# The corner table of a deformable convolution: 33 contiguous stores of 2 KB rows in place of 64 strided ones per image

**Profiler page.** The page is one execution under the profiler, slowest core; times in us unless marked ns, Lnnn a source line. Parts: engine busy times, 40 slices in busy tenths (PEclk is TensorE's granted clock), DMA queues, the critical chain, the costliest instruction groups (busy, mean ns, idle before and its releaser), DMA issues. The chain is left out here.

```text
span 7784.0 us, 89411 instructions
## 1 busy us (share of the span) xinstructions
PE 6026.0 (77%) x20859; PEld 3248.9 (42%) x20859; DVE 5308.9 (68%) x12723; ACT 3509.0 (45%) x7235; POOL 4103.9 (53%) x3869
## 2 busy tenths in 40 slices
PE   5999999999899999999876666766666666666432
PEld 2444444444388888888432232322223222232111
DVE  6999999999855556666456666666566665655556
ACT  5888888788755112222133333333333333333333
POOL 4999999999800001000045565555555555655663
PEclk9999999999999999999997887878788787888765
DMA  5444444444410000000356656566565656656557
GB/s 191 180 173 175 168 173 169 166 173 165 157 56 3 3 0 0 0 0 0 88 163 192 187 181 204 161 204 183 180 200 164 211 174 182 202 164 200 176 177 266
DMA packets 427178, 1130.57 MB, mean 145 GB/s; under 512 B 62564, under 2 KB 195058, under 8 KB 385650
## 3 DMA queue, kind: packets, MB, share of 16 engines
q0 software_dynamic: 187200, 629.56, 26.3%
q1 hardware_dynamic: 239544, 496.83, 18.4%
HBM read 997.68 MB, written 128.46 MB: 145 GB/s over the span
## 5 line engine op out<-in xcount | busy, mean ns | idle before, releaser
L1263 POOL DMA_INDIRECT d_ring<-corner_table,d_idx_now x2304 | 2206.8, 958 | 1698.3 <-issue 1031.5
L1460 PE MATMUL d_ps_s<-small,d_mix 128*128 128x128 f32 x2304 | 462.5, 335 | 1299.9 <-DVE d_mix L1636 818.9
L959 POOL TENSOR_TENSOR X<-X 128x512 f32<-128x512 f32 x1024 | 1288.8, 1275 | 172.5 <-DVE X L997 156.2
L1636 DVE SCALAR_TENSOR_TENSOR d_acc<-d_ring,d_w_now,d_mix 128x128 f32<-128x128 f32 x2304 | 661.0, 355 | 706.1 <-ACT d_mix L1310 383.5
L271 PE MATMUL prop_ps<-prop_parts,prop_w_hi 128*128 128x496 f32 (+2 forms) x4536 | 1142.3, 396 | 0.0
L997 DVE TENSOR_TENSOR_SCAN X<-X,m_pB 128x512 f32<-128x512 f32 x896 | 1133.5, 1270 | 0.0
L853 PE MATMUL m_pY<-X,small 128*128 128x512 f32 x2048 | 1040.5, 605 | 90.3 <-POOL X L959 90.0
L1460 PEld LDWEIGHTS d_ps_s<-small,d_mix 128*128 128x128 f32 x2304 | 306.9, 167 | 1789.1 <-issue 984.0
L1310 ACT ACTIVATE d_mix<-d_ring,d_w_now 128x128 f32<-128x128 f32 x2304 | 731.7, 389 | 702.9 <-DMA d_ring<-corner_table,d_idx_now 616.5
L271 PEld LDWEIGHTS prop_ps<-prop_parts,prop_w_hi 128*128 128x128 f32 x4536 | 818.2, 189 | 162.1
L1398 PE MATMUL d_ps_out<-d_samp,d_dcn_w 128*128 128x512 f32 x1152 | 785.8, 772 | 31.9 <-issue 19.0
(11 more groups left out here) (230 smaller groups left out, 7380.5 us busy)
## 6 DMA issues: line engine op xcount, KB each, us to landing
X<-c_scratch SPq DMA_DIRECT2D x256, 1024.0 KB, 4.7
corner_table<-d_tT SPq DMA_DIRECT2D x512, 128.0 KB
d_ring<-corner_table,d_idx_now POOLq DMA_INDIRECT x2304
X<-in_x SPq DMA_DIRECT2D x8, 2048.0 KB, 15.0
m_res<-in_x SPq DMA_DIRECT2D x64, 256.0 KB, 4.4
x_scratch<-m_res SPq DMA_DIRECT2D x64, 256.0 KB, 2.0
x_scratch<-X SPq DMA_DIRECT2D x8, 2048.0 KB
b_x<-x_scratch POOLq DMA_DIRECT2D x16, 1024.0 KB, 11.7
```

The lines of the kernel that those rows point to most:

```text
L959: pool.tensor_tensor(hc[:, n % NHC, :], h[:, n, :], Cb[:, n, :], ALU.mult).then_inc(s.HC, 1)
L1263: pool.indirect_dma_start(out=ring[:, m % RING, :], out_offset=None, in_=flat, in_offset=bass.IndirectOffsetOnAxis(ap=idx_now[:, c % 2, m: ...
L1460: turned = pe.transpose(ps_s[k % 3][:, t, :], R[:, k % 3, t, :], G.ident)
L1636: mixed = dve.scalar_tensor_tensor(R[:, k % 3, t, :] if corner == 3 else acc[:, t, :], ring[:, m % RING, corner * P:(corner + 1) * P], w_n ...
```

**Timings so far.**

- three runs: 7740.92, 7788.12, 7781.57 us (median 7781.57)
- profiled execution, its own time / span: 7785.8 / 7784.0 us
- busy PE / DVE / ACT / POOL: 77% / 68% / 45% / 53% of the span
- mean granted TensorE clock: 0.894
- first and last gather: 3944.0 and 7684.4 us
- gathers: 2304, busy 2206.8 us, idle before them 1698.3 us
- table stores: 512 of 128 KB
- DMA: 1130.57 MB, 427178 packets

**Reference program.**

```python
om = conv3x3(x, offset_w) + offset_b            # 27 channels: dy, dx and mask of 9 taps
o1, o2, m = jnp.split(om, 3, axis=1)
mask = jax.nn.sigmoid(m)
y0f, x0f = jnp.floor(py), jnp.floor(px)         # py, px: tap position plus offset
wy1, wx1 = py - y0f, px - x0f
def corner(yi, xi, wgt):
    valid = (yi >= 0) & (yi < H) & (xi >= 0) & (xi < W)
    idx = jnp.clip(yi, 0, H - 1) * W + jnp.clip(xi, 0, W - 1)
    g = jax.vmap(lambda xb, ib: xb[:, ib])(xf, idx)
    return g * (wgt * valid)[:, None]
samp = corner(y0, x0, (1 - wy1) * (1 - wx1)) + corner(y0, x0 + 1, (1 - wy1) * wx1) \
     + corner(y0 + 1, x0, wy1 * (1 - wx1)) + corner(y0 + 1, x0 + 1, wy1 * wx1)
samp = samp * mask[:, None]
out = jnp.einsum('bckhw,ock->bohw', samp, dcn_w) + dcn_b
# then batch norm over all images and a leaky ReLU
```

**Modification.** Tokens are no longer turned once and stored four times. Of the padded, normalised rows in `xn` (now one flat run of rows of 65, with two rows above and one below the chunk), four transposes read the same 128 positions shifted by 0, 1, 65 and 66, and so put 128 whole 2 KB table rows into PSUM. One copy moves them to `tT`, which has two buffers now, and one store of 256 KB puts them into 128 consecutive rows. An image takes 33 such rounds, one per step from T_AT, and one short store of the last row. `xc` and its copies go, as do six stores that cleared the border of table 0. The offset convolution's chunks follow each other by 4 steps instead of 5, and the loads of x1 move to other places among the stores.

```diff
-    TAB_DMA = 8 * 16
+    ROUNDS = E * E // P
+    IMAGE_STORES = (ROUNDS // 2 + 2, ROUNDS // 2)
...
-    TABLE_STRIDE = 4
-    T_TABLE = {T_AT + TABLE_STRIDE * i: i for i in range(NCH)}
-    T_TOKENS = {at - 1: i for at, i in T_TABLE.items()}
-    T_TILE = {at + 1: i for at, i in T_TABLE.items()}
-    FIRST_CHUNK_AT = max(T_TILE)
+    T_TABLE = {T_AT + m: m for m in range(ROUNDS)}
+    T_TILE = {at + 1: m for at, m in T_TABLE.items()}
+    FIRST_CHUNK_AT = T_AT + 6 + len(STEPS)
...
-        at = T_AT + 5 * i
+        at = T_AT + NT * i
...
-    FIRST_NORM_AT = T_AT + 5 * (NCH - 1)
+    X1_LOAD = {max(0, 5 * i - 6): i for i in range(1, NCH)}
+    FIRST_NORM_AT = max(T_INDEX) + 1
...
-            xn = sb2("d_xn", [P, 2, ROWS + 2, W + 2])
-            xc = sb2("d_xc", [P, CH])
+            xn = sb2("d_xn", [P, 2, (ROWS + 3) * E + 2])
-            tT = sb2("d_tT", [P, NT, P])
+            tT = sb2("d_tT", [P, 2, 4 * P])
...
-                        for c in range(NCH):
-                            if s.adding:
-                                load_x1(q + 1, c)
-                            sp.wait_ge(s_tT, NCH * q + (c + 1 + CREDIT))
+                        if s.adding:
+                            load_x1(q + 1, 0)
+                        flat = table[q % 2].rearrange("y x e -> (y x) e")
+                        for m in range(ROUNDS):
+                            if s.adding and m in X1_LOAD:
+                                load_x1(q + 1, X1_LOAD[m])
+                            after(sp, s_tT, ROUNDS * q + m)
                             apart(sp, s_passed)
-                            for yy in range(2):
-                                for dy in range(2):
-                                    for dx in range(2):
-                                        slot = 2 * dy + dx
-
-                                        dst = table[q % 2, ROWS * c + (yy + 1 - dy):ROWS * c + (yy + 1 - dy) + 2 * NT - 1:2,
-                                                    1 - dx:1 - dx + W, slot * P:(slot + 1) * P].rearrange("q x c -> x q c")
-                                        sp.dma_start(dst, tT[yy * W:(yy + 1) * W, :, :]).then_inc(s_tab, 16)
+                            sp.dma_start(flat[P * m:P * (m + 1), :], tT[:, m % 2, :]).then_inc(s_tab[m % 2], 16)
+                        sp.dma_start(flat[E * E - 1:E * E, 0:P], tT[P - 1:P, (ROUNDS - 1) % 2, P:2 * P]).then_inc(s_tab[(ROUNDS - 1) % 2], 16)
...
-                            act.activation(xc[:], G.X[:, q, CH * i:CH * (i + 1)], ACT.Identity,
-                                           bias=norms[:, 1, 1:2], scale=norms[:, 1, 0:1]).then_inc(s_xc, 1)
...
-                            act.wait_ge(s_tab, TAB_DMA * gT + CREDIT)
-                            act.activation(tT[:], ps_b[:], ACT.Copy).then_inc(s_tT, 1)
+                            act.wait_ge(s_tab[m % 2], 16 * IMAGE_STORES[m % 2] * q + 16 * (m // 2))
+                            act.activation(tT[:, m % 2, :], ps_b[:].rearrange("p t c -> p (t c)"), ACT.Copy).then_inc(s_tT, 1)
...
-                    def turn_table(q, i):
-                        gT = NCH * q + i
-                        after(pe, s_xc, gT)
-                        after(pe, s_tT, gT, 1)
-                        if i == 0:
+                    def turn_table(q, m):
+                        i = min(m // NT, NCH - 1)
+                        after(pe, s_tT, ROUNDS * q + m, 1)
+                        if m == NT * i:
+                            after(pe, s_xn, NCH * q + i)
+                        if m == 0:
                             after(pe, s_gate, NCH * q + (NCH - 1))
-                        for t in range(NT):
-                            turned = pe.transpose(ps_b[:, t, :], xc[:, t * P:(t + 1) * P], G.ident)
+                        for dy in range(2):
+                            for dx in range(2):
+                                first = P * m - E * (ROWS * i - 1) + E * dy + dx
+                                turned = pe.transpose(ps_b[:, 2 * dy + dx, :], xn[:, i % 2, first:first + P], G.ident)
```

More of the change, by code:

```diff
@@ L1026, in layers2_and_3 @@
     NCLEAR = -(-E // RING)
-    TAB_DMA = 8 * 16
+    ROUNDS = E * E // P
+    IMAGE_STORES = (ROUNDS // 2 + 2, ROUNDS // 2)
+    assert E * E == ROUNDS * P + 1 and ROUNDS % 2 == 1
     LU = GT + K7
@@ L1038, in layers2_and_3 @@
     STEPS = ((0, 5), (5, 9), (9, NM))
-    TABLE_STRIDE = 4
-    T_TABLE = {T_AT + TABLE_STRIDE * i: i for i in range(NCH)}
-    T_TOKENS = {at - 1: i for at, i in T_TABLE.items()}
-    T_TILE = {at + 1: i for at, i in T_TABLE.items()}
-    FIRST_CHUNK_AT = max(T_TILE)
+    T_TABLE = {T_AT + m: m for m in range(ROUNDS)}
+    T_TILE = {at + 1: m for at, m in T_TABLE.items()}
+    FIRST_CHUNK_AT = T_AT + 6 + len(STEPS)
     T_PE, T_ROWS, T_OFFS, T_TURN, T_MASK, T_INDEX = {}, {}, {}, {}, {}, {}
     for i in range(NCH):
-        at = T_AT + 5 * i
+        at = T_AT + NT * i
         for j in range(TAPS):
-            T_PE.setdefault(at + 5 * (j + 1) // 11, []).append((i, j))
+            T_PE.setdefault(at + NT * j // TAPS, []).append((i, j))
         T_ROWS[at - 1] = i
-        T_OFFS[at + 5] = i
-        T_TURN[at + 6] = i
-        T_MASK[at + 7] = i
+        T_OFFS[at + 4] = i
+        T_TURN[at + 5] = i
+        T_MASK[at + 6] = i
         for n, steps in enumerate(STEPS):
-            T_INDEX[at + 7 + n] = (i, steps)
+            T_INDEX[at + 6 + n] = (i, steps)
     ALL = NCH * TAPS
@@ L1057, in layers2_and_3 @@
     ADD_AT = {T_AT - 1 + 5 * i: i for i in range(NCH)}
-    FIRST_NORM_AT = T_AT + 5 * (NCH - 1)
-    ADDED = sum(at <= FIRST_NORM_AT for at in T_TURN)
-    assert FIRST_NORM_AT + 2 < ALL and all(at in T_INDEX for at in range(FIRST_NORM_AT - 3, FIRST_NORM_AT))
+    X1_LOAD = {max(0, 5 * i - 6): i for i in range(1, NCH)}
+    FIRST_NORM_AT = max(T_INDEX) + 1
+    assert max(ADD_AT) < FIRST_NORM_AT and FIRST_NORM_AT + 2 < ALL
     with ExitStack() as ctx:
@@ L1119, in layers2_and_3 @@
             s_tT = sem("d_table_tile_out")
-            s_tab = sem("d_table_stored")
+            s_clear = sem("d_second_table_cleared")
+            s_tab = [sem(f"d_table_stored{i}") for i in range(2)]
             s_math = sem("d_index_steps")
@@ L1131, in layers2_and_3 @@
             s_gn, s_gm, s_sd = sem("d_gn_steps"), sem("d_gn_moments"), sem("d_gn_deviation")
-            s_xn, s_xc, s_conv, s_mask = sem("d_xn_ready"), sem("d_xc_ready"), sem("d_offsets_summed"), sem("d_mask")
-            credited = (s_offs, s_omT, s_tabT, s_tT, s_tab, s_math, s_mix, s_turn, s_samp, s_dcn, s_out, s_xn2, s_t4, s_gate,
-                        s_t3, s_prod, s_x, s_st2, s_add, s_st1, s_gn, s_gm, s_sd, s_xn, s_xc, s_conv, s_mask)
+            s_xn, s_conv, s_mask = sem("d_xn_ready"), sem("d_offsets_summed"), sem("d_mask")
+            credited = (s_offs, s_omT, s_tabT, s_tT, s_math, s_mix, s_turn, s_samp, s_dcn, s_out, s_xn2, s_t4, s_gate,
+                        s_t3, s_prod, s_x, s_st2, s_add, s_st1, s_gn, s_gm, s_sd, s_xn, s_conv, s_mask)
             s_x3 = sem("c_x3_stored")
@@ L1142, in first_x1 @@
                     return samp[:, i, :] if i < 3 else R[:, i - 3, :, :].rearrange("p t c -> p (t c)")
-                return (gate, xc)[i - 6][:]
+                return gate[:] if i == 6 else tT[:, 0, :]
             s_wnow, s_inow, s_r0, s_st = sem("d_w_now"), sem("d_idx_now"), sem("d_corner0"), sem("d_stats")
             s_passed, s_passed_dve, s_passed_act = (sem(f"d_waits_passed{n}") for n in ("", "_dve", "_act"))
-            s_clear = sem("d_image_start_cleared")
             s_land = [sem(f"d_tap_landed{i}") for i in range(DEEP)]
@@ L1195, in _ @@
                     sp.wait_ge(s_zero, 5)
[L1196 to L1203, removed]
+                    sp.dma_start(table[0, H, W:E, P:4 * P], ring[0:1, 0, 0:3 * P]).then_inc(s_border, 16)
+                    sp.wait_ge(s_border, 16)
                     sp.wait_ge(s_const, 16 * 7)
@@ L1217, in image @@
                             sp.wait_ge(s_clear, 16 * NCLEAR)
-                        for c in range(NCH):
-                            if s.adding:
-                                load_x1(q + 1, c)
-                            sp.wait_ge(s_tT, NCH * q + (c + 1 + CREDIT))
-                            apart(sp, s_passed)
-                            for yy in range(2):
-                                for dy in range(2):
-                                    for dx in range(2):
-                                        slot = 2 * dy + dx
-                                        dst = table[q % 2, ROWS * c + (yy + 1 - dy):ROWS * c + (yy + 1 - dy) + 2 * NT - 1:2,
-                                                    1 - dx:1 - dx + W, slot * P:(slot + 1) * P].rearrange("q x c -> x q c")
-                                        sp.dma_start(dst, tT[yy * W:(yy + 1) * W, :, :]).then_inc(s_tab, 16)
+                        if s.adding:
[5 more added lines that the diff above has]
+                            after(sp, s_tT, ROUNDS * q + m)
```

(56 more changed lines are left out.)

**Estimate beforehand.** Sampling was taken to go at the pace of GpSimd's gathers, slowed by table stores. A 165 us gain, cut to two thirds, 110 us, less 10 us for the first table, gave 7680 us, range 7590 to 7790.

**After the run.** Change in run time: +0.96%.

| | kernel before | changed kernel |
|---|---|---|
| median of 10 runs each | 7767.82 us (7734.01 to 7788.12) | 7840.62 us (7813.28 to 7861.38) |
| ratio, 95% interval | | 1.0096 [1.0074, 1.0118] |
| profiled span | 7784.0 us | 7836.1 us |
| first and last gather | 3944.0 and 7684.4 us | 3975.8 and 7735.9 us |
| DMA packets | 427178 | 325492 |

The kernel became slower by 0.96%, 73 us. The page of the changed kernel: span, busy time and instructions of each engine, all DMA packets, the queue that carries the stores, the gathers (busy us, mean ns, idle before).

The account below looks back on a forecast made before the run.

Parts of the forecast that it names:

- 110 us of gain from the stores: Sampling loop: without store bursts 132 gathers take 206 us, not 230; 165 us over seven images, two thirds counted, 110 us.
- 10 us for the first pass: First table, which nothing hides: 33 serial rounds of four transposes and a copy instead of eight add 10 us.
- two windows of 100 us with 57 and 58 gathers: Sampling loop: GpSimd instructions fall to 58 and 57 per 100 us where the table is stored, against 64 during layer 2.
- a 4.84 us wait of ScalarE behind a burst of stores: Sampling loop: right behind a burst of eight stores issued over 13.53 us, ScalarE stands 4.84 us until gathers land.
- The rival named in the prediction: Sampling loop: ScalarE's copy waits for late-landing stores, 231 us lost and no gain, 8010 us; slower by over 1% 0.14.
- The rounds' work in sampling: Per image, 25 more PSUM copies (15 us, less eight token copies) and 100 more transposes (32 us); little counted, engines idle.

**Why the prediction was wrong.**

The forecast was 7680 us: 110 us of gain from the stores, less 10 us for the first pass. Measured were 7840.62 us against 7767.82.

**The main cause** is a part of the change that the prediction's sum did not hold: the offset convolution, its mask and its index arithmetic were packed from five steps a chunk into four, to keep step with the rounds, and the group norm of the next image moved with them. That alone, put into the kernel before, made it 0.71% slower [0.44%, 0.98%], 55 us, beside the measured 73. Put into the kernel before with no table made from image 1 on, it cost 0.77%. It was not taken back out of the changed kernel itself. It showed in part as VectorE's wait for ScalarE's mask at the start of the index arithmetic, 334.8 us in place of 232.6; without the table that wait grew by only 27 us, while the loss was the same. Why the packed chain costs more wasn't settled; that each of its steps holds 2.25 offset matmul taps in place of 1.8 beside the sampling is only argued.

**The second cause** is the first pass, priced at 10 us. Its first gather came 32 us later, because TensorE sets that pass's pace (busy 66.70 of 74 us before, 95.01 of 102 after). This delay is no accident of one execution: four profiled kernels with the changed first pass have their first gather at 3972.2 to 3975.8 us, three with the old one at 3943.8 to 3947.7. Turning 9 rounds there in place of 33 moved the first gather 18 us earlier and gave back 0.21%, 16 us, of the time, which alone is not clear of the noise; 8 us of the delay are the packed schedule's, counted above. Together 0.71% and 0.21% are 0.92% of the measured 0.96%; the intervals of each are about a quarter of a per cent, so the remainder is not clear of zero.

**The step that failed** is the gain of 110 us; beside it, the packed schedule was put at nothing without a reason. The prediction read two windows of 100 us with 57 and 58 gathers as the stretch in which the table is stored, one with 64 as the stretch without, and put the difference down to the stores. Over three stretches of each kind the loop made 60.2 gathers per 100 us with stores and 59.8 without; windows of 100 us vary by as much as it read (62 gathers from 4700 to 4800 us and 64 from 5100 to 5200, the first wholly and the second mostly in a stretch that stores). It read a 4.84 us wait of ScalarE behind a burst of stores as the burst's doing; a wait of 4.51 us stands ahead of the pass's first table store. Cutting the strided stores from image 1 on to one partition in place of 64, with every wait left in place, gave 1.003 [1.0009, 1.0052] of the time before: there was nothing to gain.

The Trainium skill, "DMA: Bandwidth & Descriptors", section "Specifications", gives 512 bytes as the smallest transfer that still reaches line rate. The old pieces were just that size; the run with stores of one partition shows that their traffic cost this kernel no time, and no run here measured the rate itself.

**The rival named in the prediction**, that ScalarE's copy would stand waiting for a store's landing, gave the right side by the wrong mechanism: with stores of one row in place of 128 the changed kernel took 1.0104 [1.0053, 1.0154] of the time before, no less than with full ones (1.0096).

**The rounds' work in sampling** was counted as little, because both engines had idle time there. Left out from image 1 on, the 33 rounds gave back 1.02%, but the eight chunks of before, left out likewise, gave back 0.98%. The net change is nothing that these runs can tell from zero, so the point held, though not because idle time hides the work: making a table of either kind costs the loop about 11 us an image (79 us over seven). About a third of the rounds' cost (0.38%, give or take 0.3) is the two engines waiting for each other over one PSUM tile; it went when the copy read another tile and TensorE no longer waited for the copy.

**What to carry to other kernels.**

Before pricing what a stretch costs, lay windows over whole stretches with and without the suspected work, on several images: two windows picked out of a noisy loop gave a difference that was not there. A large transfer that no engine waits for is best tested by thinning it with every wait left in place; one such run of the old kernel says what its removal can be worth at most. And price every part of a change: the rearrangement that makes the main idea fit (here a chain of five steps packed into four) can cost more than the idea moves.

**What the hardware showed that wasn't expected.**

At some places ScalarE goes on long after the work that it waits for has ended by the profile. The changed kernel's timeline: start us, duration, and in brackets ScalarE's idle time and what ended it.

```profile
4235.03 0.60 PE L1426 MATMUL l_ps_b<-small,d_xn 128*128 128x128 f32 x4
...
4245.97 0.60 ACT L1347 ACTIVATE d_tT<-l_ps_b 128x512 f32<-128x512 f32 x1 [7.02 <-remote]
```

The four transposes end by the profile at 4235.63, and the copy that waits for them begins 10.34 us later; "remote" is an event that the profile can't assign. The copy waits for the landing of the store two rounds earlier too, but with stores of one row its "remote" waits between 4400 and 7250 us were still 369.2 us, against 423.5 with full ones, so the stores' size is not the main of it. The kernel before has such waits as well, at instructions that wait for TensorE and VectorE and for no store. Its waits between 4400 and 7250 us (us in total, times, longest):

```profile
ACT l_gate L1337 <- remote: 257.1, 24, 14.0
ACT d_mask L1375 <- remote: 197.7, 20, 15.7
```

Ten microseconds a time, in a loop whose tap takes 6.5. They are in both kernels, so they don't explain the difference by themselves. Which event comes late, and what holds it back, is open.
